# Who rounds the transposed quarters in the last slab: ScalarE and VectorE, or Pool too

## The diff under test

In the last slab ScalarE made the hi of quarters 1, 2 and 3 of each group of four, and VectorE that of quarter 0. Now Pool makes those of 1 and 3, ScalarE that of 2, VectorE that of 0. In Pool's queue the two copies of a group stand around the norm factors of group I-2 (four small instructions), ahead of the row sums' factors. The other slabs are as they were.

```diff
-        def hi_on_act(q, last):
-            return q % 4 != 0 if last else q % 2 == 1
+        def hi_maker(q, last):
+            if last:
+                return ("dve", "pool", "act", "pool")[q % 4]
+            return ("dve", "act")[q % 2]
...
+            def quarter_hi(q):
+                g = (SL - 1) * SLOTS + q
+                pool.wait_ge(t_out, 2 * g + 2)
+                pool.wait_ge(t_used, g - 1)
+                pool.tensor_copy(hi[:, 2 + q % 2, :].rearrange("p (b c) -> p b c", b=2), t_dst(q)).then_inc(t_hi_pool, 1)
+
             for I in range(SUP):
+                quarter_hi(4 * I + 1)
                 if I >= 2:
                     G = I - 2
                     norm_shift(G % 2, LN1 + G)
+                quarter_hi(4 * I + 3)
...
-                    if hi_on_act(q, last):
+                    if hi_maker(q, last) == "act":
...
-                    if by_act:
-                        dve.wait_ge(t_hi_act, n_act)
+                    made = sum(hi_maker(r, last) == maker for r in range(q + 1))
+                    if maker == "act":
+                        dve.wait_ge(t_hi_act, J * ACT_HI + made)
+                    elif maker == "pool":
+                        dve.wait_ge(t_hi_pool, made)
                     else:
-                        dve.wait_ge(t_hi, n_dve)
+                        dve.wait_ge(t_hi, J * (SLOTS - ACT_HI) + made)
                     dve.tensor_tensor(lo_t, t_dst(q), f32(hi_t), ALU.subtract).then_inc(t_lo, 1)
```

More of the change, by code:

```diff
@@ L128, in gnn_stack_kernel @@
         t_hi_act = sem("t_hi_act")
+        t_hi_pool = sem("t_hi_pool")
         t_lo = sem("t_lo")
@@ L852, in slab @@
                         natural_lo(J, q + 1)
-                    by_act = hi_on_act(q, last)
-                    if not by_act:
+                    maker = hi_maker(q, last)
+                    if maker == "dve":
                         dve.wait_ge(t_out, 2 * g + 2)
@@ L881, in slab @@
                                        lambda t, i=i: cs_inv[:, i * GT + t:i * GT + t + 1])
-                    n_act = J * ACT_HI + sum(hi_on_act(r, last) for r in range(q + 1))
-                    n_dve = J * (SLOTS - ACT_HI) + sum(not hi_on_act(r, last) for r in range(q + 1))
-                    if by_act:
-                        dve.wait_ge(t_hi_act, n_act)
+                    made = sum(hi_maker(r, last) == maker for r in range(q + 1))
[3 more added lines that the diff above has]
+                        dve.wait_ge(t_hi_pool, made)
                     else:
-                        dve.wait_ge(t_hi, n_dve)
+                        dve.wait_ge(t_hi, J * (SLOTS - ACT_HI) + made)
                     dve.tensor_tensor(lo_t, t_dst(q), f32(hi_t), ALU.subtract).then_inc(t_lo, 1)
```

## The program it belongs to

```python
h = relu(layernorm(x)); x = x + (A/rowsum) @ h @ W_in + (A.T/colsum) @ h @ W_out
h = relu(layernorm(x)); x = x + (A.T @ h) / colsum[:, None]
h = relu(layernorm(x)); x = x + concat([h, A @ h]) @ W_l2
h = relu(layernorm(x)); x1 = silu(A @ h @ W + b); x = x + silu(A @ x1 @ W + b)
```

## Where the time went without the edit

| what | value |
|---|---|
| median of 3 runs | 1259.96 us (1258.78 to 1260.9) |
| profiled execution, its own time / span | 1263.41 us / 1261.6 us |
| granted TensorE clock over the span | 0.998 |
| busy: PE / DVE / ACT / POOL | 1226.7 / 977.8 / 891.6 / 124.6 us |
| 384 to 502 us: transposed hi on ACT (L598) | x22, 1058 ns each, 18.5 us idle before |
| 384 to 502 us: transposed hi on DVE (L861) | x7, 695 ns each, 6.8 us idle before |
| 384 to 502 us: transposed lo on DVE (L888) | x29, 1223 ns each, 15.0 us idle before, 14.8 of it until an ACT hi |
| 384 to 502 us: natural lo on DVE (L828) | x27, 1210 ns each, no idle before |
| 440 to 460 us: busy PE / DVE / ACT / POOL | 19.60 / 16.72 / 17.82 / 4.39 of 20 us |

### Profiler output for the unedited kernel

How to read it: one execution, slowest core, us unless ns; L and a number is a source line. 1 busy time by engine, 2 the same in 40 slices (tenths; PEclk the granted TensorE clock), 3 DMA queues, 4 the chain that set the end, 5 groups by cost and what they waited for, 6 DMA issues and landing times.

```text
span 1261.6 us, 16312 instructions
## 1 busy us (share of the span) xinstructions
PE 1226.7 (97%) x6080; PEld 1022.0 (81%) x6080; DVE 977.8 (78%) x1262; ACT 891.6 (71%) x1474; POOL 124.6 (10%) x164
## 2 busy tenths in 40 slices
PE   5999999999999999999999999999998999999998
PEld 4888888888888887878887777888887888888886
DVE  6998777787777888998998978565647946449887
ACT  5777777777777888788887787565546735448774
POOL 1000000000000223203213211010101000000000
PEclk9999999999999999999999999999999999999999
DMA  8877777878878978999999989675756867658794
GB/s 284 296 293 290 282 269 277 290 267 296 302 285 292 342 290 295 324 343 333 334 331 327 335 309 334 243 290 201 250 185 234 320 229 297 251 215 318 277 390 167
DMA packets 116655, 362.17 MB, mean 287 GB/s; under 512 B 5728, under 2 KB 12640, under 8 KB 116576
## 3 DMA queue, kind: packets, MB, share of 16 engines
q1 hardware_dynamic: 112352, 359.03, 78.6%
q10 hardware_dynamic: 4224, 2.10, 0.6%
HBM read 291.90 MB, written 69.21 MB: 286 GB/s over the span
## 4 chain that ended last, share of the span: by engine, by line
PE 83%; DVE 8%; ACT 3%; POOL 2%; issue 1%; DMA 1%; SPq 0%; ACTq 0%; POOLq 0%; DVEq 0%
PE psP L1126 20%; PE psT L1126 11%; PE psP L1128 10%; PE psT L1172 8%; PE psQ L1126 6%; PE psT L1128 5%; PE psQ L1100 4%; PE psQ L1102 4%; PE psQ L1101 4%; PE psQ L1128 3%; PE psE L1137 2%; DVE lo L1012 2%; DVE lo L1041 2%; DVE stats L764 1%; DVE lo L888 1%
## 5 line engine op out<-in xcount | busy, mean ns | idle before, releaser
L1041 DVE TENSOR_TENSOR lo<-raw,hi 128x1024 fp32r<-128x1024 f32 x231 | 277.9, 1227 | 119.2 <-ACT hi L703 118.6
L703 ACT ACTIVATE hi<-raw 128x1024 fp32r<-128x1024 f32 x231 | 241.0, 1057 | 129.7 <-PE psP L1128 76.6
L888 DVE TENSOR_TENSOR lo<-stage,hi 128x1024 fp32r<-128x1024 f32 x128 | 156.2, 1220 | 70.3 <-ACT hi L598 69.4
L1126 PE MATMUL psP<-hi,h_hi 128*128 128x512 f32 x496 | 166.3, 416 | 4.4 <-DVE lo L1041 1.9
L828 DVE TENSOR_TENSOR lo<-raw,hi 128x1024 fp32r<-128x1024 f32 x128 | 155.7, 1217 | 6.0 <-ACT hi L564 6.0
L590 ACT ACTIVATE stage<-psT 128x512 f32<-128x512 f32 x256 | 148.9, 587 | 8.8 <-PE psT L1172 8.2
L1126 PE MATMUL psP<-lo,h_hi 128*128 128x512 f32 x496 | 154.1, 392 | 0.0
L1128 PE MATMUL psP<-hi,h_lo 128*128 128x512 f32 x496 | 153.1, 390 | 0.0
L1172 PE MATMUL psT<-ident,raw 128*128 128x128 f32 x1024 | 134.5, 274 | 13.3 <-DMA raw<-in_adj_dram 13.3
L598 ACT ACTIVATE hi<-stage 128x1024 fp32r<-128x1024 f32 x72 | 76.2, 1058 | 98.4 <-PE psQ L1102 98.1
L1172 PEld LDWEIGHTS psT<-ident,raw 128*128 128x128 f32 x1024 | 119.8, 141 | 29.6 <-issue 13.5
(11 more groups left out here) (194 smaller groups left out, 2008.6 us busy)
## 6 DMA issues: line engine op xcount, KB each, us to landing
raw<-adjT_scratch SPq DMA_DIRECT2D x144, 1024.0 KB, 5.1
raw<-in_adj_dram SPq DMA_DIRECT2D x124, 1024.0 KB, 7.6
adjT_scratch<-stage SPq DMA_DIRECT2D x64, 1024.0 KB, 5.4
keep<-in_adj_dram SPq DMA_DIRECT2D x4, 1024.0 KB, 11.5
keep<-adjT_scratch SPq DMA_DIRECT2D x3, 1024.0 KB, 4.8
out_dram<-x ACTq DMA_DIRECT2D x8, 256.0 KB, 4.5
acc<-adjT_scratch SPq DMA_DIRECT2D x1, 1024.0 KB, 8.3
x<-in_x_dram SPq DMA_DIRECT2D x2, 256.0 KB, 3.2
```

The source lines that it names most:

```text
L703: act.activation(hi_at(place2(n)), tile2(n), ACT.Copy).then_inc(a_hi, 1)
L888: dve.tensor_tensor(lo_t, t_dst(q), f32(hi_t), ALU.subtract).then_inc(t_lo, 1)
L1041: dve.tensor_tensor(lo_at(place2(n)), tile2(n), f32(hi_at(place2(n))), ALU.subtract).then_inc(a_lo, 1)
L1126: pe.matmul(dst[:, b, :], wh, m[:, half[b]], start=opens, stop=False)
```

## A guess before measuring

The prediction took TensorE to bound the kernel, with VectorE's in-order waits for Pool's copies deciding the loss. It summed 4.5 us (second quarter) and 9.6 us (fourth) to 14 us, giving 1274 us, range 1264 to 1292.

## Measured

The kernel needs nearly the same time, 0.42% more.

The kernel took 1265.7 us after the change (median of 5 runs, 1264.71 to 1267.21) against 1259.99 us before it (5 runs, 1258.78 to 1261.59). The ratio is 1.0042, 95% interval 1.0029 to 1.0056: 5.7 us slower by the medians. The profiled execution took 1267.21 us with a span of 1265.4 us and a granted TensorE clock of 0.996 (0.998 before).

A forecast was written before the change was run, and what follows sets the result against it.

The forecast's parts named there:

- TensorE is the bound and has about 2 us to win: Last slab: TensorE stops only 0.40 us before the fourth quarter, in about five of eight groups; some 2 us to win.
- ScalarE's saved work: Last slab: the 17 us ScalarE saves were not on the path, so they give nothing back.
- The second quarter has no slack, 0.9 us in each of five groups, 4.5 us: Last slab, second quarter: Pool's copy time beyond 1.06 us goes straight to the end; about 0.9 us in five groups, 4.5 us.
- the copy was put at 1.7 us undisturbed: Pool's copy of 1,024 elements: estimated 1.7 us, between 1.1 and 3, plus a few tenths for overlap with VectorE's subtraction.
- The fourth quarter is worse, 1.6 us in each of six groups, 9.6 us: Last slab, fourth quarter: Pool's copy queues behind the norm factors; about 1.6 us in each of six groups, 9.6 us.
- The way that it had named to no loss: Pool's copy takes 1.06 us, relieved ScalarE removes the 0.40 us stops, norm factors run before the fourth quarter: 1258 us.

## Afterwards

### Why the kernel became slower, and by less than predicted

The terms first. A quarter's hi is its copy rounded to fp32r, its lo what VectorE subtracts to get the rest; a natural lo is the same for the untransposed tile. A step is TensorE's work for one quarter, the tile product is its product with the natural hi and lo, and four steps make a group. The slab is the last of the four column slabs of the first pass over `adj`; the kernels differ in it alone.

**The main cause: VectorE's queue waits for Pool's copies, and Pool's copy stands still while VectorE subtracts.** In the last slab a group of four quarters took 17.09 us instead of 16.14, from the third group on, and the slab 139.5 us instead of 133.8; the kernel took 1265.7 us instead of 1259.99. 0.67 of the 0.95 us of a group lie behind the second quarter's copy: it took 1.70 us, where ScalarE's took 1.06, because it began 0.81 us before VectorE's 1.22 us subtraction ended. With that subtraction cut to 8 of 1,024 columns the same copy took 1.04 us, a group 16.4 us and the slab 135.7 us. The other 0.28 us, 0.24 of them up to the tile product of the second step, come from the fourth quarter's copy, which starts only once Pool has made the norm factors; with the second quarter back on ScalarE a group still took 0.29 us more than before.

That Pool stops fully, and doesn't share, shows in a small instruction too. The scaling of 4 elements per partition took 1.17 us beside the subtraction, and ended at 449.89, 0.08 us after it; once the subtraction was over, the next one took 0.23 us, and so did the same scaling in the last group, where no subtraction ran. Rows after the change:

```profile
448.61 1.20 DVE L839 TENSOR_TENSOR lo<-raw,hi 128x1024 fp32r<-128x1024 f32 x1
...
448.72 1.17 POOL L484 TENSOR_SCALAR var_eps<-meanvar 128x4 f32<-128x4 f32 x1 [5.88 <-DVE meanvar L780]
...
449.97 0.23 POOL L485 TENSOR_SCALAR minus_mean<-meanvar 128x4 f32<-128x4 f32 x1
...
500.00 0.23 POOL L484 TENSOR_SCALAR var_eps<-meanvar 128x4 f32<-128x4 f32 x1 [5.88 <-DVE meanvar L780]
```

The Trainium skill, page "SBUF — State Buffer", section "SBUF: two separate sides", says that Pool and VectorE arbitrate for one pair of ports, that a VectorE instruction with two SBUF inputs takes it for its whole length against a Pool instruction that reads SBUF, and that the loser blocks fully. By that rule the traces agree: 1.70 and 1.34 us for a copy whose first 0.81 and 0.45 us stood beside the subtraction, 1.04 us with none. Overlap and 1.04 us add up to 1.85 and 1.49; both copies were 0.15 us shorter than that, so only some 0.15 us of a copy pass beside a subtraction.

**"TensorE is the bound and has about 2 us to win": right in kind, low in size.** Its stops in the last slab before the change were 0.40 us in one step of a group, five times. But the third group, which had no stop, took 15.51 us (401.33 to 416.84) and the later ones 16.15, so a stop seems to cost 0.6 us: an estimate from these rows is 3 us to win, and no kernel here tried it. After the change the stop at that step is 0.77 us, and the tile product two steps on begins 0.24 us later as well. The stops are only part of the 0.95 us; the rest passes as longer matmuls, for where the lo comes late the first four matmuls of a product take 1.19 us instead of 0.92, and TensorE's busy time rose by 2.8 us for the same 6080 matmuls. ScalarE's saved work (put at 17 us; its 16 copies fewer took 16.9 us in sum, its busy time fell by 14.0) bought nothing, as forecast: it was not what VectorE's chain lacked.

**"The second quarter has no slack, 0.9 us in each of five groups, 4.5 us": the mechanism right, the size a third too large.** It measured 0.67 us in five groups, 3.4 us. The parts were further off than their sum: the copy was put at 1.7 us undisturbed with a few tenths for the overlap, and is 1.04 us undisturbed with 0.66 for the overlap. The Trainium skill, page "GPSIMD Engine Reference", section 3.1, gives 1.03 cycles an element, at 1.2 GHz, for a loop with little work per element; an estimate from that page is 0.88 us for 1,024 elements, without Pool's dispatch, for which it has no figure. The trace fits that: the copy took 1.037 to 1.042 us alone, and 0.89 us from the subtraction's end in both overlaps.

The prediction had taken the length between a select of 128 elements and an addition over 512, of which neither is a copy. The addition's 1.90 us, a mean of eight, was no undisturbed price either: the one below (1.84 us) began 0.70 us before a subtraction of VectorE's ended, and VectorE's next subtraction, which came while it ran, took 2.03 us instead of 1.23. Rows of the kernel before:

```profile
591.86 1.23 DVE L1012 TENSOR_TENSOR lo<-raw,hi 128x1024 fp32r<-128x1024 f32 x1 [0.97 <-ACT hi L671]
592.39 1.84 POOL L530 TENSOR_TENSOR x<-stage,x 128x512 f32<-128x512 f32 x1 [10.58 <-ACT stage L651]
593.29 2.03 DVE L1012 TENSOR_TENSOR lo<-keep,hi 128x1024 fp32r<-128x1024 f32 x1 [0.21 <-ACT hi L671]
```

**"The fourth quarter is worse, 1.6 us in each of six groups, 9.6 us": this is the step that failed.** It measured 0.24 us in five groups and 0.7 us at the slab's last copy, about 2 us in all. At that last copy TensorE has no other work left and stands still for 0.91 us until its lo is there (0.2 us before the change). With the fourth quarter alone on Pool a group took 0.29 us more and the slab 2.4. Timelines at the end of the slab, before the change and after it:

```profile
498.52 0.50 PE L1100 MATMUL psQ<-hi,h_hi 128*128 128x512 f32 x1 [0.20 <-DVE lo L888]
```

```profile
504.17 0.50 PE L1112 MATMUL psQ<-hi,h_hi 128*128 128x512 f32 x1 [0.91 <-DVE lo L900]
```

Two terms of that 1.6 were too large. The copy took 1.04 and not 1.7 us, as nothing of VectorE's ran beside it. And it began 1.7 us later than ScalarE's hi had (4.82 instead of 3.11 us after the step's tile product), not 2.4: before the change the last norm instruction had stood beside VectorE's subtraction (0.47 us, and 0.49 us idle ahead of it); now VectorE was idle, waiting for the very copy behind it, and it took 0.20 us with no wait. So here Pool's queue ran faster just because VectorE waited for it: the waiting VectorE took nothing from it. In the trace after the change the natural lo ends at 454.99 and the tile product begins at 455.05, so that of the predicted 1.6 us only 0.24 are left.

```profile
453.78 1.21 DVE L839 TENSOR_TENSOR lo<-raw,hi 128x1024 fp32r<-128x1024 f32 x1
...
455.05 0.30 PEld L1138 LDWEIGHTS psP<-hi,h_hi 128*128 128x128 f32 x2 [0.23 <-DVE lo L839]
```

**The terms are not independent.** The prediction added the quarters up. With one alone on Pool a group lost 0.35 (the second) or 0.29 us (the fourth), with both 0.95. The fourth quarter's delay moves VectorE's next natural subtraction against the second quarter's copy, from 0.45 to 0.81 us of overlap, and the copy grows from 1.34 to 1.70 us.

**Turning the order in Pool's queue round doesn't help.** With the fourth quarter's copy ahead of the norm factors the slab took 139.4 us and the kernel 1273.31 us against 1264.88 before in the same runs: the norm shift came 3.5 us later in the group, ScalarE waited 2.69 us for it, and the copies out of psT and all behind them came late.

**The way that it had named to no loss, a copy of 1.06 us: not enough by itself.** With VectorE's subtraction cut short all of Pool's copies took 1.04 us, and the slab was still 1.9 us longer than before, since the fourth quarter's copy still began only after the norm factors.

The sum by the measured terms: 0.3 in the first groups (0.16 at 412.49, from a slab that began 0.1 earlier), 5 x 0.95, and 0.7 at the last copy, 5.75 us; the slab shows 5.7, the medians 5.7 (interval 3.7 to 7.1 by the ratio). Not settled: why the medians differ by 8.4 us from the kernel before with the order turned round, where the slab is 5.6 us longer, by 2.96 with only the fourth quarter on Pool (slab 2.4) and by 1.2 with the short subtraction (slab 1.9); the intervals hold each of these, and with only the second quarter the two agree (2.1).

### What to carry to other kernels

An idle engine is not a free one when a busy engine's in-order queue waits for it: count from the moment the input is ready to the moment the consumer can start, with what stands ahead in the helper's own queue, before counting the work it takes over. For Pool, price its instructions twice, alone and beside VectorE's instructions with two SBUF inputs, and look in the timeline at which of the two a given place will be. A price read from a row is the undisturbed one only if nothing of VectorE's ran beside that row. Two small delays on the same chain can move one another's overlaps, so try each part alone before adding them up.

### What was not expected of the hardware

- Pool rounded 128 x 1024 float32 values to fp32r in 1.04 us, as fast as ScalarE (1.06 us); VectorE's cast took 0.69 us.
- Beside a 1.2 us subtraction of VectorE's, Pool's instructions on 4 elements per partition took 1.12 to 1.26 us instead of 0.20 to 0.23, and 1.68 us where VectorE's cast (0.69 us, until 455.61) followed the subtraction: Pool's instruction ended at 455.64.
- It works the other way too: a subtraction of VectorE's that came while Pool's addition ran took 2.03 us instead of 1.23.
